# The ends of the two cross-attention layers in a transformer kernel on eight cores: another order of the steps on four engines, and the first MLP product with its high parts first

## The chip, the cores and the metric

The kernel runs on the 8 cores of one Trainium2 chip. Every core computes two of the 16 batch entries, with its own copy of the weights loaded from HBM, and no core waits for another. The time of a run is that of the slowest core, in microseconds (us) on the device. A core has five engines with their own instruction streams: PE (TensorE, matrix products), DVE (VectorE), ACT (ScalarE), POOL (GpSimd) and SP (SyncE, which here only issues DMAs). They wait for one another by semaphores.

## What is computed

Block 0 is a self-attention with 16 heads of 64 on x (z) and the context (u), followed by a norm over the model axis. Then come two cross-attention layers with 16 heads of 128 onto the same context, each with one appended bias key and value, and an MLP:

```python
def _forward(x, xf_1, xf_2, ...):
    h = _layer_norm(x, ln1_scale, ln1_offset)
    x = x + _cross_attention(h, xf_1, wq1, bq1, wk1, bk1, wv1, bv1, wo1, bo1, bias_k1, bias_v1)
    h = _layer_norm(x, ln2_scale, ln2_offset)
    x = x + _cross_attention(h, xf_2, wq2, bq2, wk2, bk2, wv2, bv2, wo2, bo2, bias_k2, bias_v2)
    h = _layer_norm(x, ln_mlp_scale, ln_mlp_offset)
    return x + jax.nn.gelu(h @ w_fc1 + b_fc1, approximate=False) @ w_fc2 + b_fc2
```

The width is 256, a sequence has 128 positions, the MLP is 1024 wide, and all is float32.

## The kernel before

**Products in three passes.** A matrix product of float32 precision is made from rounded operands: each operand is split into a high part (hi, rounded) and a low part (lo, what is left), and PE adds hi by lo, lo by hi and hi by hi (`three_pass`, lines 146 to 148). One such product of 256 columns is one row of the timeline. Weights come as 128 x 1024 pieces: SP loads one into one of four `raw` buffers, ACT writes its high part (`split`, line 479), and the low part is made by DVE (columns 0 to 448, line 692) and by GpSimd (the other 576, line 417). The lists SPLIT_... and PIECES set the order of pieces, which all engines keep.

**Jobs.** K and V projections of the cross attention don't depend on x, only on the context, so they are fill work for PE: `project` makes job K j or V j (two heads each, 12 products) into one of two PSUM banks in turn, and a job may start when the bank of the job before last has been evacuated (`wait_emptied`) and its weight piece is split (`wait_split`). ACT evacuates K (line 506) and the query Q (line 513), DVE evacuates V (line 717). A query job of layer ly needs the normed input of that layer.

**The end of a layer** (n = ly + 1 counts the norms; norm 0 stands ahead of layer 0 and is written elsewhere). DVE adds the attention's output to X, one half for each batch entry, and makes mean and variance `mv` (line 736). ACT takes the root (`norm_std`, line 529), with the function table loaded before. DVE makes the reciprocal and `xn` (lines 741, 744; the buffer is named pTA in the trace). PE transposes xn in four 128 x 128 blocks (`normed_transposes`, line 1017), kt 0 into bank AUX, kt 1 into TB[0]. `scale_offset` scales half 0 on DVE and half 1 on ACT (hT, in the trace pTB; lines 749 and 534), and casts it to its high part (hT_hi, in the trace q0h; lines 752 and 537). DVE then makes the low part of half 0 (line 754) and, in `normed_low`, that of half 1 (line 759); each raises `hT_lo_ready`. Between the layers PE has the five jobs BETWEEN = k3, v3, k4, v4, k5 of layer 1, three ahead of the transposes and two behind them, and the pieces kv(1,5) and kv(1,6) (SPLIT_BETWEEN) are split; k5 is the first user of kv(1,5), k6 that of kv(1,6). Behind the five jobs PE goes on with layer 1: query 0, then v5, scores of head 0, query 1, k6.

**GpSimd's bias addition** (`add_bias`, line 423): the output bias of the layer, loaded by SP over both entries, is added to X once xn has been made of it. DVE's additions of the next layer's output to X wait for it, and so does SP's next bias load.

**The MLP** has four chunks of 256: PE makes chunk j's two halves of 128 hidden rows into the halves of bank j, ACT applies Gelu and casts, DVE makes the low part, and PE multiplies with the second weight. At the end of layer 1 PE has no fill jobs; it runs warm-up products (`keep_warm`, line 1024) around the transposes.

Of the kernel before, what the change touches and what calls it, by code (L numbers as in the profile page):

```python
# [27 lines left out]
P = 128  # L28
# [3 lines left out]
KT = L // P  # L32
# [3 lines left out]
LAYERS = 2  # L36
# [120 lines left out]
def build(nc, d, out):  # L157
    with ExitStack() as ctx:
# [91 lines left out]
        def flat(tile):  # L250
            return tile.rearrange("p b l -> p (b l)")
# [150 lines left out]
        def _(pool):  # L402
# [16 lines left out]
            def add_bias(n):  # L419

                pool.wait_ge(out_bias_in, 16 * B * (n + 1))
                pool.wait_ge(xn_ready, B * (n + 1))
                pool.tensor_tensor(flat(X[:]), flat(X[:]), flat(out_bias[:]), ALU.add).then_inc(bias_added, 1)

            def bias_k(ly):
# [37 lines left out]
        def _(act):  # L463
# [154 lines left out]
            for ly in range(LAYERS):  # L618
# [31 lines left out]

                load_table(ACT.Sqrt)
                evac_next = iter(job for job in (BETWEEN if ly == 0 else []) if job[0] == "K")
                if ly == 0:
                    evac(next(evac_next))
                norm_std(ly + 1)
                if ly == 0:
                    for piece in SPLIT_BETWEEN:
                        split(piece)
                    evac(next(evac_next))
                scale_offset(ly + 1)  # L660
                for job in evac_next:
                    evac(job)
                if ly == LAYERS - 1:
# [15 lines left out]
        def _(dve):  # L679
# [184 lines left out]
            for ly in range(LAYERS):  # L864
# [28 lines left out]
                norm_rows(ly + 1)  # L893
                if ly == 0:
                    evac(next(evac_next))
                    split(SPLIT_BETWEEN[0])
                scale_offset(ly + 1)
                normed_low(ly + 1)
                if ly == 0:
                    evac(next(evac_next))  # L900
# [12 lines left out]
        def _(pe):  # L913
# [201 lines left out]
            for ly in range(LAYERS):  # L1115
# [22 lines left out]
                        head_output(ly, h - 4)  # L1138
                fill = iter(BETWEEN if ly == 0 else [])
                if ly == 0:  # L1140
                    for _ in range(3):
                        project(next(fill))
                else:

                    keep_warm(WARM_NORM)
# [19 lines left out]
            for j in range(MLP_CHUNKS):  # L1165
                wait_split(pe, ("mlp", j))
                hi, lo = hi_lo(("mlp", j))
                for i in range(2):
                    for kt in range(KT):
                        pe.wait_ge(hT_lo_ready, KT * LAYERS + kt + 1)  # L1170
                        cut = slice(256 * kt + P * i, 256 * kt + P * i + P)
                        ins = three_pass(pe, banks[j][:, 256 * i:256 * i + 256], hi[:, cut], lo[:, cut], hT_hi[:, kt], hT_lo[:, kt],
                                         kt == 0, kt == KT - 1)
                ins.then_inc(fc1_done, 1)
            for j in range(MLP_CHUNKS):
                second(j)
# [83 lines left out]
```

## Time and profile before

| | us |
|---|---|
| median of 3 runs | 262.13 (261.67 to 262.37) |
| profiled execution, its own time | 261.61 |
| its span, slowest core | 259.8 |
| span of the eight cores | 257.8 to 259.8 |
| busy on core 0: PE, DVE, ACT, POOL | 247.3, 189.4, 189.0, 96.6 |

The span runs from the first to the last instruction of a core; a run's own time has 1.8 us more around it. A row of the timeline gives the start, the length, the engine, the line of the kernel, what is written and read, and in brackets how long the engine had been idle and whose work released it. Successive products overlap in the records, so a product of 0.28 us is followed by the next after 0.12 us. The granted clock is a share of TensorE's full clock of 2.4 GHz; its other level is half of it.

### The profile page before, as it was taken

The page shows a single profiled execution, that of the slowest core. Times are in us where ns is not written, and L with a number is a line of the kernel's source. Part 1 is how long each engine was busy: PE and PEld are TensorE (multiplying, and loading weights), DVE is VectorE, ACT ScalarE, POOL GpSimd, SP SyncE. Part 2 cuts the span into 40 slices and gives each one's busy share as a digit, 9 for nine tenths or more (in the row PEclk, how much of TensorE's full clock was granted, in tenths as well). Part 3 has the DMA queues.
Part 4 walks back from the last instruction along what each step waited for, and adds up shares of the span by engine and source line. Part 5 has one row for each costly group of instructions (what it writes and reads, how often), then busy time and mean ns, then how long its engine had stood idle before and what let it go on. Part 6 is the DMA issues. An engine that isn't in the chain of part 4 may idle for free.

```text
span 259.8 us, 5740 instructions; the slowest of 8 cores (257.8 to 259.8 us)
## 1 busy us (share of the span) xinstructions
PE 247.3 (95%) x1966; PEld 221.8 (85%) x1966; DVE 189.4 (73%) x449; ACT 189.0 (73%) x493; POOL 96.6 (37%) x82
## 2 busy tenths in 40 slices
PE   6699999999999999999999999999699999999895
PEld 6678878787787787889899999999699999998795
DVE  2469896967678896559577888986937899985631
ACT  4579985877669877557977878766568899865480
POOL 2265552444134561524542232622625264600100
PEclk9799999999999999999999999999979999999999
DMA  6997436534020342435673622644724366200001
GB/s 142 274 226 230 136 118 162 45 111 132 0 82 3 122 124 81 126 120 163 160 245 85 161 85 83 186 139 110 174 81 161 86 201 209 38 0 0 3 1 40
DMA packets 10076, 30.18 MB, mean 116 GB/s; under 512 B 1120, under 2 KB 2880, under 8 KB 10048
## 3 DMA queue, kind: packets, MB, share of 16 engines
q1 hardware_dynamic: 9616, 28.25, 38.4%
q10 hardware_dynamic: 432, 1.57, 2.5%
q8 instruction: 16, 0.26, 0.4%
q14 instruction: 12, 0.10, 0.2%
HBM read 29.54 MB, written 0.28 MB: 115 GB/s over the span
## 4 chain that ended last, share of the span: by engine, by line
PE 68%; DVE 11%; ACT 9%; issue 7%; DMA 2%; POOL 1%; SPq 0%; ACTq 0%; DVEq 0%
PE bank L146 16%; PE bank L148 13%; PE bank L147 13%; PE bank L1000 6%; PE bank L970 6%; PE bank L985 5%; PE bank L1126 3%; ACT v_sb L630 3%; PE bank L1045 2%; DMA u_raw<-in_u 2%; PE bank L1036 2%; ACT av_hi L624 2%; DVE av_lo L767 2%; DVE v_sb L779 1%; ACT long_hi L479 1%
## 5 line engine op out<-in xcount | busy, mean ns | idle before, releaser
L417 POOL TENSOR_TENSOR short_lo<-raw,short_hi 128x576 fp32r<-128x576 f32 (+1 forms) x34 | 48.8, 1438 | 57.2 <-ACT short_hi L479 57.2
L417 POOL TENSOR_TENSOR long_lo<-raw,long_hi 128x576 fp32r<-128x576 f32 x17 | 25.2, 1483 | 39.7 <-ACT long_hi L479 39.4
L479 ACT ACTIVATE short_hi<-raw 128x1024 fp32r<-128x1024 f32 (+1 forms) x34 | 34.3, 1011 | 1.5 <-DMA raw<-in_w_halves 1.5
L630 ACT ACTIVATE v_sb<-bank,c_nmax 128x129 f32<-128x129 f32 x64 | 23.0, 366 | 14.1 <-DVE c_nmax L876 13.8
L692 DVE TENSOR_TENSOR short_lo<-raw,short_hi 128x448 fp32r<-128x448 f32 (+1 forms) x34 | 27.5, 810 | 3.3 <-ACT short_hi L479 3.3
L443 POOL TENSOR_TENSOR pB<-pB,rsumB 128x512 f32<-128x512 f32 x16 | 17.0, 1062 | 34.7 <-DVE pA L816 34.7
L146 PE MATMUL bank<-q0h,long_hi 128*128 128x256 f32 x64 | 20.8, 325 | 2.5 <-DVE v_sb L717 2.3
L779 DVE TENSOR_SCALAR v_sb<-v_sb,c_rsum 128x128 f32<-128x128 f32 x64 | 21.4, 376 | 1.1
L571 ACT ACTIVATE pA<-bank,nmaxA 128x256 f32<-128x256 f32 x32 | 14.9, 471 | 9.4 <-DVE nmaxA L803 9.2
L803 DVE TENSOR_REDUCE nmaxA<-bank 128x2 f32<-128x512 f32 x16 | 11.0, 689 | 13.7 <-PE bank L970 13.6
L506 ACT ACTIVATE k_sb<-bank,small 128x256 f32<-128x256 f32 x32 | 13.5, 474 | 9.9 <-PE bank L148 9.8
L1126 PE MATMUL bank<-k_sb,v_sb 128*128 128x129 f32 x128 | 20.2, 281 | 0.2
L1045 PE MATMUL bank<-v_sb 128*128 128x128 f32 x128 | 19.5, 274 | 0.0
L146 PE MATMUL bank<-c_lo,short_hi 128*128 128x256 f32 x64 | 19.1, 299 | 0.0
L146 PE MATMUL bank<-short_lo,c_hi 128*128 128x256 f32 x64 | 18.9, 295 | 0.0
L146 PE MATMUL bank<-long_lo,av_hi 128*128 128x256 f32 x64 | 18.5, 288 | 0.2 <-DVE av_lo L767 0.2
L624 ACT ACTIVATE av_hi<-bank,small 128x256 fp32r<-128x256 f32 x32 | 15.3, 478 | 4.3 <-PE bank L1045 4.3
L148 PE MATMUL bank<-short_hi,c_hi 128*128 128x256 f32 x64 | 18.4, 287 | 0.0
L147 PE MATMUL bank<-short_hi,c_lo 128*128 128x256 f32 x64 | 18.3, 286 | 0.0
L767 DVE SCALAR_TENSOR_TENSOR av_lo<-bank,small,av_hi 128x256 fp32r<-128x256 f32 x32 | 15.3, 479 | 4.0 <-ACT av_hi L624 3.6
L147 PE MATMUL bank<-q0h,long_lo 128*128 128x256 f32 x64 | 18.1, 283 | 0.0
L148 PE MATMUL bank<-q0h,long_hi 128*128 128x256 f32 x64 | 18.0, 282 | 0.0
(162 smaller groups left out, 874.1 us busy)
## 6 DMA issues: line engine op xcount, KB each, us to landing
raw<-in_w SPq DMA_DIRECT2D x47, 512.0 KB, 4.1
raw<-in_w_halves SPq DMA_DIRECT2D x4, 256.0 KB, 5.4
v_sb<-shift_dram ACTq DMA_DIRECT2D x2, 512.0 KB, 5.9
u_raw<-in_out_biases SPq DMA_DIRECT2D x6, 128.0 KB, 8.3
shift<-shift_dram SPq DMA_DIRECT2D x1, 512.0 KB, 6.1
shift<-shift_dram ACTq DMA_DIRECT2D x1, 512.0 KB, 6.6
X<-in_x SPq DMA_DIRECT2D x1, 256.0 KB, 3.0
u_raw<-in_u SPq DMA_DIRECT2D x1, 256.0 KB, 5.8
```

What stands on the lines that cost most here:

```text
L146: pe.matmul(out, w_hi, m_lo, start=start, stop=False, skip_group_check=skip)
L147: pe.matmul(out, w_lo, m_hi, start=False, stop=False, skip_group_check=skip)
L148: return pe.matmul(out, w_hi, m_hi, start=False, stop=stop, skip_group_check=skip)
L417: pool.tensor_tensor(lo[:, cut], raw_of(piece)[:, cut], hi[:, cut].bitcast(F32), ALU.subtract).then_inc(split_lo_pool, 1)
L479: act.activation(hi[:, cut], raw_of(piece)[:, cut], ACT.Copy).then_inc(split_hi_act, 1)
L624: act.activation(half_of(av_hi, u), weighted(u), ACT.Identity, bias=param(ly, BIAS_V, h - 4, 1)).then_inc(av_hi_ready, 1)
L630: ins = act.activation(cp[u % 3][:, b, :], SB[u % 2][:, 256 * b:256 * b + P + 1], ACT.Exp, bias=c_nmax[:, u % 3, b:b + 1], accum_out=c_sum ...
L692: dve.tensor_tensor(lo[:, cut], raw_of(piece)[:, cut], hi[:, cut].bitcast(F32), ALU.subtract).then_inc(split_lo_dve, 1)
L767: dve.scalar_tensor_tensor(half_of(av_lo, u), weighted(u), param(ly, BIAS_V, h - 4, 1), half_of(av_hi, u).bitcast(F32), ALU.add, ALU.subtr ...
L779: ins = dve.tensor_scalar(row, row, c_rsum[:, i, b:b + 1], None, ALU.mult)
L1045: ins = pe.matmul(weighted(u)[:, P * b:P * b + P], v_sb[:, b, P * (h - 3):P * (h - 3) + P], cpT[u % 2][:, b, :], start=True, stop=True)
L1126: ins = pe.matmul(SB[u % 2][:, 256 * b:256 * b + P + 1], q_sb[u % 2][:, b, :], k_sb[:, h - 1, b, :], start=True, stop=True)
```

## The change

On ACT, between the layers, `norm_std` comes ahead of the evacuation of k3, kv(1,5)'s split stays ahead of `scale_offset`, the evacuation of k4 comes behind `scale_offset`, and kv(1,6)'s split behind that. At the end of layer 1 there are no such jobs, so ACT's order is the same there. On DVE kv(1,5)'s low part moves from ahead of the three steps of half 0 to behind them. On PE two jobs in place of three stand ahead of the transposes. On GpSimd the bias addition waits in addition for both low parts of hT, at all three norms. In the MLP's first product PE makes, for each chunk, the four products with hT's high part of kt 0, the four of kt 1, and then the four with the low parts; it waits for each high part, then for each low part. The products are the same twelve. No transfer is added or removed.

```diff
--- before.py
+++ after.py
@@ -420,6 +420,8 @@
 
                 pool.wait_ge(out_bias_in, 16 * B * (n + 1))
                 pool.wait_ge(xn_ready, B * (n + 1))
+
+                pool.wait_ge(hT_lo_ready, KT * (n + 1))
                 pool.tensor_tensor(flat(X[:]), flat(X[:]), flat(out_bias[:]), ALU.add).then_inc(bias_added, 1)
 
             def bias_k(ly):
@@ -650,14 +652,14 @@
 
                 load_table(ACT.Sqrt)
                 evac_next = iter(job for job in (BETWEEN if ly == 0 else []) if job[0] == "K")
+                norm_std(ly + 1)
                 if ly == 0:
                     evac(next(evac_next))
-                norm_std(ly + 1)
+                    split(SPLIT_BETWEEN[0])
+                scale_offset(ly + 1)
                 if ly == 0:
-                    for piece in SPLIT_BETWEEN:
-                        split(piece)
                     evac(next(evac_next))
-                scale_offset(ly + 1)
+                    split(SPLIT_BETWEEN[1])
                 for job in evac_next:
                     evac(job)
                 if ly == LAYERS - 1:
@@ -893,8 +895,9 @@
                 norm_rows(ly + 1)
                 if ly == 0:
                     evac(next(evac_next))
+                scale_offset(ly + 1)
+                if ly == 0:
                     split(SPLIT_BETWEEN[0])
-                scale_offset(ly + 1)
                 normed_low(ly + 1)
                 if ly == 0:
                     evac(next(evac_next))
@@ -1138,7 +1141,7 @@
                         head_output(ly, h - 4)
                 fill = iter(BETWEEN if ly == 0 else [])
                 if ly == 0:
-                    for _ in range(3):
+                    for _ in range(2):
                         project(next(fill))
                 else:
 
@@ -1165,12 +1168,17 @@
             for j in range(MLP_CHUNKS):
                 wait_split(pe, ("mlp", j))
                 hi, lo = hi_lo(("mlp", j))
-                for i in range(2):
-                    for kt in range(KT):
-                        pe.wait_ge(hT_lo_ready, KT * LAYERS + kt + 1)
-                        cut = slice(256 * kt + P * i, 256 * kt + P * i + P)
-                        ins = three_pass(pe, banks[j][:, 256 * i:256 * i + 256], hi[:, cut], lo[:, cut], hT_hi[:, kt], hT_lo[:, kt],
-                                         kt == 0, kt == KT - 1)
+                for kt in range(KT):
+                    pe.wait_ge((hT0_hi_ready, hT1_hi_ready)[kt], LAYERS + 1)
+                    for i in range(2):
+                        cut, half = slice(256 * kt + P * i, 256 * kt + P * i + P), banks[j][:, 256 * i:256 * i + 256]
+                        pe.matmul(half, hi[:, cut], hT_hi[:, kt], start=kt == 0 and i == 0, stop=False, skip_group_check=True)
+                        pe.matmul(half, lo[:, cut], hT_hi[:, kt], start=False, stop=False, skip_group_check=True)
+                for kt in range(KT):
+                    pe.wait_ge(hT_lo_ready, KT * LAYERS + kt + 1)
+                    for i in range(2):
+                        cut, half = slice(256 * kt + P * i, 256 * kt + P * i + P), banks[j][:, 256 * i:256 * i + 256]
+                        ins = pe.matmul(half, hi[:, cut], hT_lo[:, kt], start=False, stop=kt == KT - 1, skip_group_check=True)
                 ins.then_inc(fc1_done, 1)
             for j in range(MLP_CHUNKS):
                 second(j)
```

DVE from the last statistics of layer 0 on, before. pTA is xn, pTB is hT, q0h its high or low part, v_sb<-bank a V evacuation, short_lo<-raw a weight piece's low part:

```order
L736 BN_AGGR mv<-stats 128x2 [waits stats_ready] x2
L741 RECIPROCAL rstd<-std 128x2 [waits std_ready]
L744 TENSOR_SCALAR pTA<-X,mv,rstd 128x256 [waits rstd_ready]
L744 TENSOR_SCALAR pTA<-X,mv,rstd 128x256
L717 TENSOR_TENSOR v_sb<-bank,shift 128x2x256 [waits shift_in0,av_done,proj_done]
L692 TENSOR_TENSOR short_lo<-raw,short_hi 128x448 [waits split_hi_act]
L749 TENSOR_SCALAR pTB<-bank,small 128x256 [waits hT_done]
L752 CAST q0h<-pTB 128x256 [waits hT0_ready]
L754 TENSOR_TENSOR q0h<-pTB,q0h 128x256 [waits hT0_hi_ready]
L759 TENSOR_TENSOR q0h<-pTB,q0h 128x256 [waits hT1_hi_ready]
L717 TENSOR_TENSOR v_sb<-bank,v_sb 128x2x256 [waits shift_in1,av_done,proj_done]
```

and of the change:

```order
L738 BN_AGGR mv<-stats 128x2 [waits stats_ready] x2
L743 RECIPROCAL rstd<-std 128x2 [waits std_ready]
L746 TENSOR_SCALAR pTA<-X,mv,rstd 128x256 [waits rstd_ready]
L746 TENSOR_SCALAR pTA<-X,mv,rstd 128x256
L719 TENSOR_TENSOR v_sb<-bank,shift 128x2x256 [waits shift_in0,av_done,proj_done]
L751 TENSOR_SCALAR pTB<-bank,small 128x256 [waits hT_done]
L754 CAST q0h<-pTB 128x256 [waits hT0_ready]
L756 TENSOR_TENSOR q0h<-pTB,q0h 128x256 [waits hT0_hi_ready]
L694 TENSOR_TENSOR short_lo<-raw,short_hi 128x448 [waits split_hi_act]
L761 TENSOR_TENSOR q0h<-pTB,q0h 128x256 [waits hT1_hi_ready]
L719 TENSOR_TENSOR v_sb<-bank,v_sb 128x2x256 [waits shift_in1,av_done,proj_done]
```

The low part of kv(1,5) moved behind three of the four hT steps.

ACT in the same place, before. k_sb<-bank is a K evacuation (two rows), short_hi<-raw a weight piece's high part, std the root:

```order
L469 ACTIVATE warm<-eps 128x1
L506 ACTIVATE k_sb<-bank,small 128x2x128 [waits s_done,proj_done]
L506 ACTIVATE k_sb<-bank,small 128x2x128
L529 ACTIVATE std<-mv,eps 128x2 [waits mv_ready]
L479 ACTIVATE short_hi<-raw 128x1024 [waits proj_done,raw_in1]
L479 ACTIVATE short_hi<-raw 128x1024 [waits proj_done,raw_in2]
L506 ACTIVATE k_sb<-bank,small 128x2x128 [waits s_done,proj_done]
L506 ACTIVATE k_sb<-bank,small 128x2x128
L534 ACTIVATE pTB<-bank,small 128x256 [waits hT_done]
L537 ACTIVATE q0h<-pTB 128x256 [waits hT1_ready]
L506 ACTIVATE k_sb<-bank,small 128x2x128 [waits s_done,proj_done]
L506 ACTIVATE k_sb<-bank,small 128x2x128
```

and of the change:

```order
L471 ACTIVATE warm<-eps 128x1
L531 ACTIVATE std<-mv,eps 128x2 [waits mv_ready]
L508 ACTIVATE k_sb<-bank,small 128x2x128 [waits s_done,proj_done]
L508 ACTIVATE k_sb<-bank,small 128x2x128
L481 ACTIVATE short_hi<-raw 128x1024 [waits proj_done,raw_in1]
L536 ACTIVATE pTB<-bank,small 128x256 [waits hT_done]
L539 ACTIVATE q0h<-pTB 128x256 [waits hT1_ready]
L508 ACTIVATE k_sb<-bank,small 128x2x128 [waits s_done,proj_done]
L508 ACTIVATE k_sb<-bank,small 128x2x128
L481 ACTIVATE short_hi<-raw 128x1024 [waits proj_done,raw_in2]
L508 ACTIVATE k_sb<-bank,small 128x2x128 [waits s_done,proj_done]
L508 ACTIVATE k_sb<-bank,small 128x2x128
```

The root moved ahead of the first K evacuation, one weight piece and the second K evacuation behind the two hT steps.

PE at the start of the MLP, one chunk, before. q0h stands for both parts of hT here:

```order
L1024 MATMUL bank<-mean_w,ones 128x128 x4
L146 MATMUL bank<-q0h,short_hi 128x256 [waits hT_lo_ready,split_lo_pool,split_lo_dve]
L147 MATMUL bank<-q0h,short_lo 128x256
L148 MATMUL bank<-q0h,short_hi 128x256
L146 MATMUL bank<-q0h,short_hi 128x256 [waits hT_lo_ready]
L147 MATMUL bank<-q0h,short_lo 128x256
L148 MATMUL bank<-q0h,short_hi 128x256
L146 MATMUL bank<-q0h,short_hi 128x256 [waits hT_lo_ready]
L147 MATMUL bank<-q0h,short_lo 128x256
L148 MATMUL bank<-q0h,short_hi 128x256
```

and of the change:

```order
L1027 MATMUL bank<-mean_w,ones 128x128 x4
L1175 MATMUL bank<-q0h,short_hi 128x256 [waits hT0_hi_ready,split_lo_pool,split_lo_dve]
L1176 MATMUL bank<-q0h,short_lo 128x256
L1175 MATMUL bank<-q0h,short_hi 128x256
L1176 MATMUL bank<-q0h,short_lo 128x256
L1175 MATMUL bank<-q0h,short_hi 128x256 [waits hT1_hi_ready]
L1176 MATMUL bank<-q0h,short_lo 128x256
L1175 MATMUL bank<-q0h,short_hi 128x256
L1176 MATMUL bank<-q0h,short_lo 128x256
L1181 MATMUL bank<-q0h,short_hi 128x256 [waits hT_lo_ready]
L1181 MATMUL bank<-q0h,short_hi 128x256
L1181 MATMUL bank<-q0h,short_hi 128x256 [waits hT_lo_ready]
```

The first product waits for a high part now, and the ones that read a low part come last.

## Rows read from the trace of the kernel before

**Rows 1.** Spans and mean granted clock by core.
```profile
core 0: 259.8 us, clock 0.987
...
core 4: 257.8 us, clock 1.000
core 5: 259.3 us, clock 0.987
```

**Rows 2.** Timeline of core 0, PE: start, us, instruction, idle before and releaser.
```profile
182.83 0.60 PE L1017 MATMUL bank<-small,pTA 128*128 128x128 f32 x4
...
184.67 0.28 PE L146 MATMUL bank<-c_lo,short_hi 128*128 128x256 f32 x1
...
185.97 0.28 PE L148 MATMUL bank<-c_hi,short_hi 128*128 128x256 f32 x1
188.23 0.36 PE L146 MATMUL bank<-q0h,long_hi 128*128 128x256 f32 x1 [1.98 <-DVE v_sb L717]
```

**Rows 3.** The same view of core 0 ahead of the MLP, all engines.
```profile
243.28 1.27 POOL L423 TENSOR_TENSOR X<-X,u_raw 128x512 f32<-128x512 f32 x1 [15.69 <-DVE pTA L744]
...
243.46 1.28 PE L1024 MATMUL bank<-mean_w,ones 128*128 128x128 f32 x10
...
244.14 0.56 DVE L752 CAST q0h<-pTB 128x256 fp32r<-128x256 f32 x1
...
245.30 0.35 PE L146 MATMUL bank<-q0h,short_hi 128*128 128x256 f32 x1 [0.56 <-DVE q0h L754]
```

**Rows 4.** Clock in 40 slices; busy us by engine, clock, DMA: core 0, core 5.
```profile
PEclk9799999999999999999999999999979999999999
...
189.00:193.00 4.00, 4.00 (x23) 4.00 (x22) 1.26 (x3) 3.02 (x5) 0.76 (x1) 0.57 0.40 131
...
189.00:193.00 4.00, 3.94 (x34) 3.98 (x35) 1.36 (x3) 2.92 (x5) 0.00 (x0) 1.00 0.39 134
```

**Rows 5.** Timeline of core 4 around its first query of layer 1.
```profile
187.54 0.36 PE L146 MATMUL bank<-q0h,long_hi 128*128 128x256 f32 x1 [1.98 <-DVE v_sb L717]
...
188.54 0.48 ACT L513 ACTIVATE v_sb<-bank,small 128x256 f32<-128x256 f32 x1 [2.10 <-PE bank L148]
...
192.59 0.52 PEld L1126 LDWEIGHTS bank<-k_sb,v_sb 128*128 128x128 f32 x4 [0.32 <-ACT v_sb L513]
```

**Rows 6.** Timeline of core 0, DVE at the end of layer 0.
```profile
180.13 0.30 DVE L736 BATCH_NORM_AGGREGATE mv<-stats 128x2 f32<-128x6 f32 x2
...
181.47 0.74 DVE L744 TENSOR_SCALAR pTA<-X,mv,rstd 128x256 f32<-128x256 f32 x2
...
184.09 0.53 DVE L749 TENSOR_SCALAR pTB<-bank,small 128x256 f32<-128x256 f32 x1
184.66 0.96 DVE L752 CAST q0h<-pTB 128x256 fp32r<-128x256 f32 x1
185.65 1.38 DVE L754 TENSOR_TENSOR q0h<-pTB,q0h 128x256 fp32r<-128x256 f32 x1
...
187.29 0.68 DVE L717 TENSOR_TENSOR v_sb<-bank,v_sb 128x512 f32<-128x512 f32 x1
187.90 0.61 DVE L692 TENSOR_TENSOR short_lo<-raw,short_hi 128x448 fp32r<-128x448 f32 x1
```

**Rows 7.** The cast at the first norm, core 0, DVE.
```profile
120.73 0.30 DVE L752 CAST q0h<-pTB 128x256 fp32r<-128x256 f32 x1
```

**Rows 8.** Timeline of core 0, POOL at the end of layer 0.
```profile
182.26 3.21 POOL L417 TENSOR_TENSOR short_lo<-raw,short_hi 128x576 fp32r<-128x576 f32 x2 [5.58 <-ACT short_hi L479]
185.43 1.33 POOL L423 TENSOR_TENSOR X<-X,u_raw 128x512 f32<-128x512 f32 x1
```

**Rows 9.** Timeline of core 0, ACT at the end of layer 0.
```profile
180.21 0.84 ACT L506 ACTIVATE k_sb<-bank,small 128x256 f32<-128x256 f32 x2 [1.90 <-PE bank L148]
180.94 0.29 ACT L529 ACTIVATE std<-mv,eps 128x2 f32<-128x2 f32 x1
181.12 2.01 ACT L479 ACTIVATE short_hi<-raw 128x1024 fp32r<-128x1024 f32 x2
```

## The prediction

> **What bounds the kernel now.** I read the spans of the cores first, because the time is that of the slowest: core 0 has 259.8 us at a granted clock of 0.987, core 4 has 257.8 at 1.000, core 5 has 259.3 [rows 1]. Times here are core 0's unless another is named. Then the page's shares: PE is busy for 95% of the span, so what can be won is PE's pauses, PE's clock, and nothing else. The timeline of PE shows where the pauses are: one at the end of layer 0 of the cross attention, 1.98 us ahead of the first query projection of layer 1, released by DVE's v_sb [rows 2], and one of 0.56 us ahead of the MLP, released by DVE's low part [rows 3]. The third view is the clock: in the 40 slices it is below 9 only in the second and in the thirtieth, 188.4 to 194.9 us, and between 189 and 193 us core 0 has 0.57, most of it at the lower of the two levels (1.2 GHz), while core 5 has 1.00 [rows 4]; PE had just paused for those 1.98 us. The price of that fall: from the first query projection to the end core 0 needs 259.8 - 188.23 = 71.6 us, core 4, which kept its clock, 257.8 - 187.54 = 70.3 us, so 1.3 us [rows 1, 2, 5]. Core 1 is the only other core that fell there.
>
> **Who makes PE wait at the layer's end.** DVE. Its list there is: second mv, rstd, xn twice, the v3 job's v_sb, the weight low part, three steps on the first half of hT, the low part of the second half, v4's v_sb, and only then does PE's Q start [rows 2, 6]. Two of them are stretched because GpSimd works on SBUF at the same time: the cast of hT takes 0.96 us against 0.30 at the first norm, where GpSimd was idle [rows 6, 7]; it ends 0.15 after GpSimd's second split (182.26 + 3.21 = 185.47). The low part behind it takes 1.38 us and ends 0.27 after GpSimd's bias addition (185.43 + 1.33 = 186.76) [rows 6, 8].
>
> **The square root first.** mv is complete at 180.13 + 0.30 = 180.43, the root starts at 180.94 because the k3 evacuation stands ahead of it from 180.21 [rows 6, 9]. It can now start at about 180.46: 0.48 earlier. rstd and xn follow as before (root to xn 0.53, both xn 0.74), so xn is complete at 180.99 + 0.74 = 181.73. The evacuation of k3 moves to 180.7 to 181.5. Its bank is wanted by k4, and k4 is now behind the transposes, at 182.05: covered by half a us.
>
> **Transposes behind two jobs.** A k job is 12 products 0.118 apart (k5 from 184.67 to 185.97 is 11 steps), so with k4 taken out v3's last product is issued at 182.83 - 1.41 = 181.42 [rows 2]. The transposes start there on the first xn, wait for the second, and leave PE free at 182.05 (181.73, plus 0.3 for the last two with their hand-over). That is a new pause of about 0.25 us, and hT is complete nearly 1.0 us earlier than now. k4 and v4 then run to 182.05 + 2 x 1.45 = 184.9.
>
> **Weight split behind the first half.** DVE: v3's v_sb from 181.65, next step 0.60 later (as from 187.29 to 187.90), scaled half 182.25 to 182.8; it reads PSUM, and its 0.53 at 184.09 was not stretched though GpSimd ran. ACT splits kv(1,5) from 181.4 to 182.45, as the first of the pair that takes 2.01 now, so GpSimd's low part of it runs from 182.54 for 1.43 (an estimate: the pair takes 3.21, with a DVE step let in between) to 183.97 [rows 8, 9]. So the cast still meets GpSimd: it ends about 184.12, not 185.62. The low part behind it meets nobody now, since the bias addition is held until all low parts are ready: 0.42 us, 184.15 to 184.55. Then kv(1,5)'s low part on DVE, 0.6 us without a collision, ready at 185.1; the second half's low part, 0.35 to the next step, to 185.45; v4's v_sb to 186.05 [rows 6].
>
> **The added waits.** k5's projection needs kv(1,5), which was ready 0.5 us before its start and is now late: 185.1 plus 0.15 for the hand-over gives 185.25 against 184.9 on PE, a new pause of 0.35 us. k5 takes 1.45 and Q can start at **186.75 instead of 188.23**, with everything it needs (hT_lo 185.45, v4's bank 186.05) there. Behind Q stands v5, which wants k5's bank: ACT has it evacuated at 187.75, some 0.3 us after Q's products. The bias addition on GpSimd has behind it only layer 1's first weight split, whose high part ACT makes after the table load, some 3 us later; SP's next bias load waits for it, behind many weight loads. At the first norm the addition already stands behind the splits and the low parts; nothing changes. kv(1,6)'s hi part moves behind the k4 evacuation, to 184.5 to 185.55, GpSimd's part to 185.6 to 187.05, DVE's to about 187.6. Its user k6 comes about 2 us later.
>
> The weak step is who takes SBUF first, the cast or GpSimd. Bounds from the same rows: if the cast and the low part both go first, GpSimd's split ends at about 184.95 and k5 starts at 185.1 (Q 186.6); if only the cast does, the low part ends 184.97 and Q is at 187.15. I take 186.75, since GpSimd's start (182.54) is 0.28 ahead of the cast's (182.82). In the Trainium skill the page "SBUF — State Buffer", section "Who interferes with whom", states that VectorE and GpSimd hold a shared port pair for a whole instruction and that issue order decides who is blocked. The stretched 0.96 and 1.38 agree with it; were it a sharing of bandwidth instead, the cast would be lengthened less and Q would come up to 0.3 us earlier still.
>
> **Does it reach the end?** Behind the first Q the path of an undisturbed core is ACT's: query evacuated at 188.54, table load, weight split, exp, next query, and for that PE's second scores at 192.59 wait [rows 5]. ACT's query evacuation moves by the full 1.48. PE's own path moves by 1.2 (v5 waits 0.3 for k5's bank), but it is the earlier of the two there, so it bounds the gain from below, and I take 1.45. There no wait is tied to a fixed time: the later pauses are DVE and ACT steps that all shift.
>
> **MLP, high parts first.** PE starts at 245.30, on DVE's low part [rows 3]. Now it needs only the cast. This takes 0.56 now, since GpSimd's addition runs from 243.28 to 244.55; without it 0.30 [rows 7], so 244.44, and PE could follow at once. The ten warm-up passes have their last issue at 243.46 + 10 x 0.116 = 244.62, so PE starts at 244.62: **0.68 us earlier**. Eight products on the high parts (0.96 us) cover both low parts (ready by about 245.25, needed at 245.58) and ACT's half. From there PE is gapless to the end but for the last pieces, the Gelu steps lie beside it with several us to spare. The bias addition, now after 245.3, is wanted only by the last two additions of DVE, some 10 us later.
>
> **The sum.** Cores that kept their clock lose 1.45 + 0.68 = 2.1 us: core 5 goes from 259.3 to 257.2. Cores 0 and 1 also lose the 1.3, if PE's pauses of 0.25, 0.35 and 0.3 us in place of 1.98 don't let the clock fall: 256.4. The slowest core is then core 5: 259.8 to 257.2, 2.6 us less. The profiled execution took 261.61 around its span of 259.8, so 259.0; the median of the runs, 262.13, lies 0.5 above it, so **259.5 us**.
>
> **Rivals.**
> 1. *The clock still falls.* For: two of eight cores fell after the pause. Against: behind the 0.56 us ahead of the MLP, and everywhere else after the second slice, core 0's clock stays at 9 (90% or more) [rows 3, 4]. The price is 1.3 us in a core: cores 0 and 1 end at 257.7 (260.0 us in the runs), core 5 if it is hit at 258.5 (260.8). In the Trainium skill the page "TensorE: Matmul & The Clock Gate", section "A second HAM failure mode: psum-queue depth-cycling", tells of a kernel in which frequent short pauses between groups of matmuls made the clock swing between its two levels; the change makes three short pauses out of one long, so this rival gets its chance. No row of this trace shows a fall after short pauses alone.
> 2. *Most of the layer-end gain stays behind*, because DVE meets GpSimd at two more steps; only the root's 0.48 arrives, the pause stays long and the clock falls: 259.8 - 0.48 - 0.68 = 258.6, so 260.9.
> 3. *Changing between halves costs.* In the new MLP order PE changes the half of the bank 8 times for each chunk instead of 2. If each change cost what a first product costs more than the ones after it (0.36 against 0.28 in length at 188.23 and 185.97, so 0.08), 6 more changes x 4 chunks x 0.08 = 1.9 us would be given back: 261.4, no difference. Against: k5 changes halves in its middle, and its 11 steps are 1.30 us, 0.118 each, with no room for it [rows 2].
> 4. *Slower: k5 held by the second split.* If DVE comes to kv(1,5)'s low part only after GpSimd has begun kv(1,6)'s at 185.6 (I have 184.55, so 1.05 us to spare), it waits to 187.05 and ends at about 187.5. k5 starts at 187.65, Q at 189.15, 0.9 us later than now, PE pauses 2.7 us and the clock falls everywhere: core 5 at 259.3 + 0.9 + 1.3 - 0.7 = 260.8, so 263.1.
>
> **Chances.** Forecast (258.7 to 260.1) 0.66; rival 1, 0.12; rival 2, 0.09; rival 3 or MLP gain alone, 0.04; rival 4, 0.05; better than 258.7 0.04. The range from 258.4 to 261.0 leaves out rivals 3 and 4 and little else. What a measurement can tell from no change is 0.3%, 0.8 us: faster (below 261.3) 0.88, same 0.07, slower 0.05.
>
> **What would show it.** Right: the root about 0.03 us behind mv; the cast about 1.3 us long but ended 1.5 us earlier relative to mv; hT's low part at 0.42; two PE pauses under 0.5 us ahead of the first Q; clock 1.00 in all cores at 187 to 193; PE's MLP start 0.2 us behind the cast. Wrong: a pause over 1 us ahead of k5 or v5; a start-to-start over 0.12 in the MLP; a new stretch at 1.2 GHz; layer 1 longer than before from Q to the MLP.

## The result

The changed kernel takes **259.56 us** (median of 4 runs, 259.11 to 259.95) where the kernel before, run beside it, took 262.25 (261.67 to 262.63). The ratio is 0.989, with a 95% interval of 0.987 to 0.991: faster by about 2.7 us, or 1.1%. The forecast was 259.5. One run of e2 (287.73 us) and one of e6 (287.16), in which four cores had a granted clock of 0.81 to 0.88, are left out of every median and mean below.

The profiled execution took 259.95 us. Its spans by core, to be laid beside [rows 1]; the columns are the span and the mean granted clock:

```profile
core 0: 257.0 us, clock 1.000
...
core 2: 258.2 us, clock 0.993
...
core 5: 256.1 us, clock 1.000
core 6: 257.3 us, clock 0.987
```

Six of the eight cores end between 256.1 and 257.2 us. The slowest is core 2, and what it lacks, it lacked before the change comes into play: it has its mean and variance of layer 0 at 182.03 us, where core 5 of before, the latest then, had them at 180.95. So the two ends of the layers are read from mv on, not from the start. The clock row of the page (core 2's here), which had a second 7 in the thirtieth slice [rows 4], has only the one near the start now:

```profile
PEclk9979999999999999999999999999999999999999
```

The timeline of core 2, PE, at the end of layer 0 (start, us, instruction, idle before and releaser), beside [rows 2]:

```profile
183.37 0.76 PE L1020 MATMUL bank<-small,pTA 128*128 128x128 f32 x4
...
183.88 0.36 PE L146 MATMUL bank<-c_lo,short_hi 128*128 128x256 f32 x1
...
186.68 0.27 PE L148 MATMUL bank<-short_hi,c_hi 128*128 128x256 f32 x1
187.05 0.39 PE L146 MATMUL bank<-c_lo,short_hi 128*128 128x256 f32 x1
...
188.59 0.28 PE L146 MATMUL bank<-q0h,long_hi 128*128 128x256 f32 x1
...
189.77 0.35 PE L146 MATMUL bank<-short_lo,c_hi 128*128 128x256 f32 x1 [0.31 <-ACT k_sb L508]
```

The transposes come at 183.37, k4's first product at 183.88, k5's at 187.05, the first query projection at 188.59. From the start of mv (182.03) that is 6.56 us, against 188.23 - 180.13 = 8.10 before. The pause of 1.98 us is gone; in its place there are one of 0.25 ahead of k5 (186.68 + 0.12 to 187.05) and one of 0.31 ahead of v5, on ACT's evacuation of k5. DVE in the same stretch, beside [rows 6]:

```profile
182.03 0.30 DVE L738 BATCH_NORM_AGGREGATE mv<-stats 128x2 f32<-128x6 f32 x2
...
182.90 0.74 DVE L746 TENSOR_SCALAR pTA<-X,mv,rstd 128x256 f32<-128x256 f32 x2
...
184.15 0.54 DVE L751 TENSOR_SCALAR pTB<-bank,small 128x256 f32<-128x256 f32 x1
184.72 1.28 DVE L754 CAST q0h<-pTB 128x256 fp32r<-128x256 f32 x1
186.04 0.43 DVE L756 TENSOR_TENSOR q0h<-pTB,q0h 128x256 fp32r<-128x256 f32 x1
186.38 0.62 DVE L694 TENSOR_TENSOR short_lo<-raw,short_hi 128x448 fp32r<-128x448 f32 x1
...
187.25 0.69 DVE L719 TENSOR_TENSOR v_sb<-bank,v_sb 128x512 f32<-128x512 f32 x1
```

The low part behind the cast takes 0.43 us, not 1.38; but the cast takes 1.28 us, longer than before. ACT and POOL, beside [rows 9] and [rows 8]:

```profile
182.37 0.29 ACT L531 ACTIVATE std<-mv,eps 128x2 f32<-128x2 f32 x1 [2.16 <-DVE mv L738]
182.57 0.82 ACT L508 ACTIVATE k_sb<-bank,small 128x256 f32<-128x256 f32 x2
183.28 1.06 ACT L481 ACTIVATE short_hi<-raw 128x1024 fp32r<-128x1024 f32 x1
...
186.31 1.06 ACT L481 ACTIVATE short_hi<-raw 128x1024 fp32r<-128x1024 f32 x1
```

```profile
184.42 1.43 POOL L417 TENSOR_TENSOR short_lo<-raw,short_hi 128x576 fp32r<-128x576 f32 x1 [5.83 <-ACT short_hi L481]
187.45 1.43 POOL L417 TENSOR_TENSOR short_lo<-raw,short_hi 128x576 fp32r<-128x576 f32 x1 [1.59 <-ACT short_hi L481]
188.83 1.66 POOL L425 TENSOR_TENSOR X<-X,u_raw 128x512 f32<-128x512 f32 x1
```

The root starts 0.34 us behind the start of mv instead of 0.81. GpSimd's part of kv(1,5) starts at 184.42, 0.30 ahead of the cast, and ends at 185.85; the cast ends 0.15 later, at 186.00. GpSimd's bias addition, at 188.83, stands behind its part of kv(1,6). Ahead of the MLP, beside [rows 3], all engines of core 2:

```profile
241.12 0.29 ACT L531 ACTIVATE std<-mv,eps 128x2 f32<-128x2 f32 x1 [1.74 <-DVE mv L738]
...
242.71 1.28 PE L1027 MATMUL bank<-mean_w,ones 128*128 128x128 f32 x10
...
243.38 0.29 DVE L754 CAST q0h<-pTB 128x256 fp32r<-128x256 f32 x1
...
243.82 0.36 PE L1175 MATMUL bank<-q0h,short_hi 128*128 128x256 f32 x1
...
244.64 1.29 POOL L425 TENSOR_TENSOR X<-X,u_raw 128x512 f32<-128x512 f32 x1 [17.83 <-DVE q0h L761]
...
245.32 0.28 PE L1175 MATMUL bank<-q0h,short_hi 128*128 128x256 f32 x1
```

The root of the last norm and the second chunk's first product, in core 0 of before:

```profile
241.86 0.29 ACT L529 ACTIVATE std<-mv,eps 128x2 f32<-128x2 f32 x1 [1.74 <-DVE mv L736]
...
246.81 0.28 PE L146 MATMUL bank<-q0h,short_hi 128*128 128x256 f32 x1
```

The cast takes 0.29 us, the addition has moved behind it, and PE starts 2.70 us behind the root (243.82 - 241.12) where it was 245.30 - 241.86 = 3.44: 0.74 us won. It starts straight behind its ten warm-up passes, 0.15 us after the cast's end (243.67).

### The profile page after: what moved, and what is told of

The parts are those of the page before. It is cut to its first block, busy times and chain, and to the rows that moved or that the text cites. A ratio compares the mean times of both kernels' runs of the same rounds, so it can differ in the third digit from the quotient of the medians.

```text
span 258.2 us, 5740 instructions; the slowest of 8 cores (256.1 to 258.2 us)
## 1 busy us (share of the span) xinstructions
PE 246.9 (96%) x1966; PEld 220.3 (85%) x1966; DVE 187.7 (73%) x449; ACT 188.8 (73%) x493; POOL 97.0 (38%) x82
## 4 chain that ended last, share of the span: by engine, by line
PE 69%; DVE 11%; ACT 8%; issue 6%; DMA 3%; SPq 1%; POOL 1%; ACTq 0%
PE bank L146 15%; PE bank L148 12%; PE bank L147 12%; PE bank L1003 6%; PE bank L973 6%; PE bank L988 5%; PE bank L1129 3%; DMA raw<-in_w 3%; PE bank L1048 2%; PE bank L1039 2%; ACT v_sb L632 2%; ACT av_hi L626 2%; DVE av_lo L769 2%; DVE v_sb L781 1%; ACT long_hi L481 1%
## 5 line engine op out<-in xcount | busy, mean ns | idle before, releaser
L481 ACT ACTIVATE long_hi<-raw 128x1024 fp32r<-128x1024 f32 x17 | 18.0, 1062 | 0.0
L147 PE MATMUL bank<-c_hi,short_lo 128*128 128x256 f32 x64 | 18.0, 281 | 0.0
```

The lines of the kernel that those rows point to most:

```text
L147: pe.matmul(out, w_lo, m_hi, start=False, stop=False, skip_group_check=skip)
L481: act.activation(hi[:, cut], raw_of(piece)[:, cut], ACT.Copy).then_inc(split_hi_act, 1)
```

## Three measures, and all kernels in one table

The spread of the cores at the start (they come to mv of layer 0 up to 2.9 us apart, in e3) hides differences of a few tenths. These three measures don't depend on it, and agree among the eight cores of one execution to about 0.15 us, apart from the fallen clock: **Q**, from the start of mv of layer 0 to the first query projection of layer 1; **layer 1**, from that mv to the mv of the last norm; **MLP**, from the root of the last norm to PE's first MLP product. "Fallen" counts the cores of the profiled execution whose clock was under 1.00 between 182 and 198 us, and "mean span" is taken over all cores and runs. The row of before has the profiled execution's measures and the median of the runs beside the changed kernel; in the runs beside the experiments it was 262.0 to 262.4. e1 to e4, e5 to e8, and e9 with e10 ran on three chips, so their times are compared by the ratio to the runs of before beside them. Only the intervals of e2 and e8 lie apart from the changed kernel's. What separates the others from it are the three measures, each seen in all eight cores.

| kernel | us, median | ratio to before, interval | Q | layer 1 | MLP | fallen | mean span |
|---|---|---|---|---|---|---|---|
| before | 262.25 | | 8.10 | 60.2 (61.4 where fallen) | 3.44 | 2 of 8 | 259.1 to 259.3 |
| the change | 259.56 | 0.989 (0.987 to 0.991) | 6.54 | 58.7 | 2.71 | 0 | 256.7 |
| e1 layer ends only | 260.07 | 0.992 (0.990 to 0.995) | 6.54 | 58.7 | 3.44 | 0 | 257.3 |
| e2 MLP only | 261.38 | 0.997 (0.9954 to 0.9985) | 8.10 | 60.2 (61.4) | 2.71 | 5 of 8 | 258.5 |
| e3 no new wait | 259.58 | 0.990 (0.988 to 0.992) | 6.54 | 58.7 | 2.98 | 0 | 256.8 |
| e4 earlier split on ACT | 258.41 | 0.986 (0.984 to 0.988) | 6.18 | 58.4 | 2.71 | 0 | 256.1 |
| e5 three jobs | 259.88 | 0.991 (0.989 to 0.993) | 7.02 | 59.2 | 2.71 | 0 | 257.1 |
| e6 root second | 259.10 | 0.989 (0.986 to 0.991) | 6.65 | 58.8 | 2.70 | 0 | 256.5 |
| e7 DVE's split ahead | 258.88 | 0.989 (0.986 to 0.991) | 6.18 | 58.4 | 2.71 | 0 | 256.4 |
| e8 warm pause | 261.49 | 0.998 (0.9965 to 0.9995) | 8.11 | 60.2 | 3.44 | 0 | 258.7 |
| e9 e4 and e7 | 258.58 | 0.984 (0.980 to 0.988) | 6.18 | 58.4 | 2.71 | 0 | 256.2 |
| e10 e4 and first norm | 258.73 | 0.985 (0.982 to 0.988) | 6.17 | 58.4 | 2.71 | 0 | 256.1 |

## Experiments: where the time came from

### The layer ends alone, the MLP alone

The layer ends alone is the changed kernel with the old loop of the first MLP product and

```diff
-                pool.wait_ge(hT_lo_ready, KT * (n + 1))
+                if n < LAYERS:
+                    pool.wait_ge(hT_lo_ready, KT * (n + 1))
```

> The changed kernel with the MLP part undone: the first MLP product in the old order (three passes for each half and kt), and GpSimd's bias addition of the last norm without the new wait. The layer-end edits stay. Theory (two separate gains, 1.45 us at the end of layer 0 and 0.7 us at the MLP): the time from mv of layer 0 to the first query projection is 6.55 us as in the changed kernel (8.10 before), the root of the last norm to PE's MLP start is 3.44 us as before, and the time is about 260.3 us, 0.7 above the changed kernel. Rival (the gain is mostly the clock that no longer falls): 259.7 us, since the clock stays up here too.

The MLP alone is the kernel before with the new loop and this wait for the last norm only (`if n == LAYERS`).

> The kernel before with the MLP part alone: the new order of the first MLP product, and GpSimd's addition of the last norm behind the low parts. Theory: root of the last norm to PE's MLP start 2.70 us instead of 3.44, first query projection still 8.10 us behind mv with a PE pause of 1.98 us, some cores at the lower clock behind it, time 0.7 us under before, about 261.5 us. Rival (a change of half costs inside the MLP): start-to-start of the products over 0.12 us in the MLP and no gain, 262.2 us.

Both came out as the theory had them in the measures: e1 has Q 6.54 and MLP 3.44, e2 has Q 8.10 and MLP 2.71. The times are 260.07 us, between theory (260.3) and rival (259.7), and 261.38. The gains are separate and nearly add up in the mean span: e1 takes 2.0 us off it, clock included, e2 0.8, both together 2.5. e2 also ran with the old pause, and shows what the pause does to the clock: five of its eight cores had fallen. Two of them, the window's last columns being clock, DMA share and GB/s; core 0 first, then core 1:

```profile
182.00:198.00 16.00, 13.96 (x104) 13.51 (x102) 11.23 (x19) 10.91 (x26) 7.05 (x5) 0.89 0.50 139
```

```profile
182.00:198.00 16.00, 13.70 (x114) 13.15 (x113) 11.04 (x22) 11.34 (x30) 8.93 (x6) 1.00 0.40 137
```

Core 0 needs 61.39 us from mv to mv, core 1 60.23, with the same pause of 1.98 us in both. So a fall costs 1.2 us.

### Is it the pause that lets the clock fall?

```diff
                 for job in fill:
                     project(job)
+                if ly == 0:
+                    keep_warm(7)
```

> The kernel before with seven warm-up products (14 passes, 1.65 us) in PE's pause of 1.98 us ahead of the first query of layer 1; nothing else. It keeps PE at work without moving the query. Theory (the pause is what lets the clock fall, in about a quarter of the cores, for 1.2 us each): query still 8.10 us behind mv, clock 1.00 in all cores from 182 to 198 us, mv to mv of the last norm 60.2 us in all eight cores, the mean span of the cores 0.35 us under before and the time 0.5 us under, 261.7 us. Rival (the fall has another cause, such as the chip's power): cores at 0.89 in that stretch remain, 262.2 us.

In core 0 of e8, the warm-up products and the query projection on PE:

```profile
185.41 1.72 PE L1024 MATMUL bank<-mean_w,ones 128*128 128x128 f32 x14
187.55 0.36 PE L146 MATMUL bank<-q0h,long_hi 128*128 128x256 f32 x1 [0.42 <-DVE v_sb L717]
```

The query isn't moved, PE's pause is 0.42 us, and no core falls: mv to mv is 60.2 to 60.3 in all eight. The runs without a trace show it by the mean clock over the whole span, though not one by one: a dip near the start alone gives 0.987 (core 5 of before), the fall with a shorter such dip the same (core 0), and only the fall with a dip as long as core 5's gives less (core 1, 0.980). So a count of the cores under 0.985 finds a part of the fallen ones. In the 12 runs of e8 none of 96 cores was under 0.985, against 18 of 128 in the runs of before beside it. The mean span is 0.4 us under before, the median 0.5. So the clock's part of the result is 0.4 to 0.5 us, and the pause causes it. In the traces the new pauses of 0.25 and 0.31 us let no core fall, nor does the 0.52 of e5 below. Among the runs of e1, which has these pauses too, one core of 48 had 0.980 and a span of 259.5 us (the run of 261.27); it has no trace, so whether it fell there stays open. None of the changed kernel's 32 was under 0.986. No trace has a pause between 0.6 and 1.9 us at this place. The page "TensorE: Matmul & The Clock Gate" of the Trainium skill, section "A second HAM failure mode: psum-queue depth-cycling", on which rival 1 leaned, tells of a swinging clock under frequent short pauses; no trace here shows one.

### GpSimd's new wait

```diff
                 pool.wait_ge(xn_ready, B * (n + 1))
-
-                pool.wait_ge(hT_lo_ready, KT * (n + 1))
```

> The changed kernel without GpSimd's new wait for the low parts, at all three norms; all else as changed. Theory as the prediction had it (the wait keeps the addition off DVE's low part at the end of layer 0): the low part behind the cast grows from 0.43 to about 1.4 us, the query comes 0.9 us later, 260.4 us. Rival (ACT's later split of kv(1,6) already holds GpSimd there, so the wait does nothing at the end of layer 0): the query still 6.55 us behind mv, and only at the MLP the cast grows from 0.29 to 0.56 us, PE's start by 0.2 us: 259.8 us.

The prediction's reading fell. POOL of core 0 in e3, without the wait, and its cast and MLP start:

```profile
182.35 1.43 POOL L417 TENSOR_TENSOR short_lo<-raw,short_hi 128x576 fp32r<-128x576 f32 x1 [5.83 <-ACT short_hi L479]
185.39 1.43 POOL L417 TENSOR_TENSOR short_lo<-raw,short_hi 128x576 fp32r<-128x576 f32 x1 [1.61 <-ACT short_hi L479]
186.77 1.66 POOL L423 TENSOR_TENSOR X<-X,u_raw 128x512 f32<-128x512 f32 x1
```

```profile
238.98 0.30 ACT L529 ACTIVATE std<-mv,eps 128x2 f32<-128x2 f32 x1 [1.73 <-DVE mv L736]
...
240.39 1.27 POOL L423 TENSOR_TENSOR X<-X,u_raw 128x512 f32<-128x512 f32 x1 [15.66 <-DVE pTA L744]
...
241.25 0.56 DVE L752 CAST q0h<-pTB 128x256 fp32r<-128x256 f32 x1
...
241.96 0.36 PE L1173 MATMUL bank<-q0h,short_hi 128*128 128x256 f32 x1
```

At the end of layer 0 the addition stands behind kv(1,6)'s low part with or without the wait, since ACT now makes that piece's high part late; Q is 6.54. The wait works at the last norm alone, where nothing stands ahead of the addition: there the cast takes 0.56 us without it and MLP 2.98. So of the 0.74 us at the MLP 0.46 are the new order of the products (3.44 to 2.98) and 0.27 the wait on top of it (2.98 to 2.71). What the wait alone would give under the old order wasn't run.

## Experiments: which of the layer-end edits does what

### DVE's weight split behind the half

The edit of DVE's order is undone:

```diff
-                scale_offset(ly + 1)
                 if ly == 0:
                     split(SPLIT_BETWEEN[0])
+                scale_offset(ly + 1)
                 normed_low(ly + 1)
```

> The changed kernel with DVE's low part of kv(1,5) ahead of the three steps of half 0 again. DVE and GpSimd are then released by the same high part. Theory (DVE starts 0.05 us sooner and gets through first): its low part takes 0.6 us, the cast still waits for GpSimd, k5 has no pause, and the query waits for v4's evacuation, 6.4 us behind mv; 259.4 us. Rival (GpSimd is first): the low part takes 2 us, half 1's low part then meets kv(1,6) on GpSimd, the query comes 8.0 us behind mv, 261.0 us.

Q is 6.18 in place of 6.54, and mv to mv 58.4 in place of 58.7: this edit of the change **costs 0.36 us**. The theory's 6.4 rested on a wait for v4's evacuation; this ends at 186.56 (185.88 + 0.68), ahead of the query at 186.93, which PE reaches without a pause. DVE and POOL of core 0 in e7:

```profile
183.09 0.62 DVE L694 TENSOR_TENSOR short_lo<-raw,short_hi 128x448 fp32r<-128x448 f32 x1
183.63 0.54 DVE L751 TENSOR_SCALAR pTB<-bank,small 128x256 f32<-128x256 f32 x1
184.21 0.96 DVE L754 CAST q0h<-pTB 128x256 fp32r<-128x256 f32 x1
185.20 0.43 DVE L756 TENSOR_TENSOR q0h<-pTB,q0h 128x256 fp32r<-128x256 f32 x1
```

```profile
183.14 1.88 POOL L417 TENSOR_TENSOR short_lo<-raw,short_hi 128x576 fp32r<-128x576 f32 x1 [5.91 <-ACT short_hi L481]
```

One high part releases both engines. DVE starts 0.05 us sooner and takes its 0.62; GpSimd's 1.43 grows to 1.88. The page "SBUF — State Buffer" of the Trainium skill, section "Who interferes with whom", states that whoever issues first has the shared port pair for the whole instruction while the other is blocked, and that a DVE instruction with at most one SBUF input, outside the two-port modes, does not contend. The 1.88, which is 1.43 and most of DVE's 0.62, agrees, and so does the 0.54 of the scaled half, whose data come from PSUM, beside it. The cast, which waits for GpSimd in either order, now waits 0.96 in place of 1.28 with the split already done ahead of it. With the split behind it DVE stands still through most of the cast and splits later, and k5 waits.

### Two more edits, and one that was not undone

ACT's root is second again, behind k3's evacuation (e6), or PE has three jobs ahead of the transposes (e5):

```diff
-                norm_std(ly + 1)
                 if ly == 0:
                     evac(next(evac_next))
+                norm_std(ly + 1)
+                if ly == 0:
                     split(SPLIT_BETWEEN[0])
```

> The changed kernel with the evacuation of k3 ahead of the root again. Theory (the root is 0.48 us later, but ACT's split of kv(1,5) is then 0.25 us earlier, GpSimd with it, and the cast is held less long): query 6.7 us behind mv instead of 6.54, time 259.7 us. Rival (the root's delay goes through, as the prediction added it up): query 7.0 us behind mv, 260.0 us.

```diff
-                    for _ in range(2):
+                    for _ in range(3):
                         project(next(fill))
```

> The changed kernel with three jobs ahead of the transposes again instead of two. Theory (the edits overlap, because k5 waits for kv(1,5)'s low part either way): the transposes come 1.4 us later, but the cast no longer meets GpSimd, so DVE's low part of kv(1,5) is only 0.25 us later and the query is 6.85 us behind mv instead of 6.54; time about 259.9 us. Rival (the transposes' 1.0 us is the main part of the gain at the layer's end): query 7.5 us behind mv, 260.6 us.

In e6 the root is 0.47 us later (0.81 behind the start of mv, not 0.34), and Q only 0.11: 6.65. ACT's split of kv(1,5) is earlier instead, GpSimd is done sooner, and the cast takes 0.57. The median of 259.10 is not above the changed kernel's; 0.11 us is too little for it to show. In e5 Q is 7.02, between theory (6.85) and rival (7.5): the cast takes 0.30, GpSimd long being done, yet k5 waits 0.52 us for the split behind it:

```profile
187.18 0.36 PE L146 MATMUL bank<-c_lo,short_hi 128*128 128x256 f32 x1 [0.52 <-DVE short_lo L694]
```

The transposes start 3.01 us behind the start of mv in e5 (core 0) and 1.34 in the change. So their move is worth 0.48 us, not the 1.67 by which it brings them forward.

Undone one at a time, the layer-end edits change Q by 0.11 (root), 0.48 (jobs), -0.36 (DVE's split) and 0 us (wait). These are prices with all others in place, and they are far from adding up to 1.56. The fifth, on ACT, was undone in no run: kv(1,6)'s split and k4's evacuation behind `scale_offset`. The rows point to it. Before, GpSimd's two parts in a row ended at 185.47 and the cast 0.15 later, and the bias addition behind them held the low part to 187.03 [rows 6, 8]; in the change the second part starts at 187.45, behind all the hT steps. That it is the largest piece is argued from this, not shown.

### Taking the collision away

If the cast is long because GpSimd starts 0.3 us ahead of it, an earlier high part should free both. ACT has a pause of 2.16 us ahead of the root:

```diff
+                if ly == 0:
+                    split(SPLIT_BETWEEN[0])
                 norm_std(ly + 1)
                 if ly == 0:
                     evac(next(evac_next))
-                    split(SPLIT_BETWEEN[0])
```

> The changed kernel with ACT's split of kv(1,5) moved ahead of the root, into ACT's pause of 2.1 us before mv. Theory (the cast is lengthened by 1.0 us because GpSimd's part of kv(1,5) starts 0.3 us ahead of it): GpSimd is done before the cast, which takes 0.3 us; kv(1,5) is split before PE wants it, k5 starts without a pause, the query is 6.2 us behind mv, time 0.35 us under the changed kernel, 259.2 us. Rival (it collides with xn instead, or the split holds up the root since its piece comes late): xn over 0.74 us or the root later, and no gain or a loss: 259.6 us or more.

```profile
180.79 0.30 DVE L739 BATCH_NORM_AGGREGATE mv<-stats 128x2 f32<-128x6 f32 x2
...
183.49 0.29 DVE L755 CAST q0h<-pTB 128x256 fp32r<-128x256 f32 x1
183.81 0.42 DVE L757 TENSOR_TENSOR q0h<-pTB,q0h 128x256 fp32r<-128x256 f32 x1
184.16 0.62 DVE L695 TENSOR_TENSOR short_lo<-raw,short_hi 128x448 fp32r<-128x448 f32 x1
```

```profile
180.01 1.43 POOL L417 TENSOR_TENSOR short_lo<-raw,short_hi 128x576 fp32r<-128x576 f32 x1 [2.68 <-ACT short_hi L481]
```

GpSimd is done at 181.44, before xn is made; the cast takes 0.29 and k5 has no pause. Q is 6.18, 0.36 us less than the change, as expected. The median fell by 1.15 us, 258.41 against 259.56. Of that 0.4 is this, and 0.5 is that in its four runs the cores lay closer together (slowest less mean 0.5 us, against 1.0 in the change's); nothing shows that the edit does this, and nothing accounts for the last 0.2 to 0.3.

e9 has both that edit and e7's:

> The changed kernel with both: ACT's split of kv(1,5) ahead of the root, and DVE's low part of it ahead of the three steps of half 0. Theory (PE is the bound there once k5 has no pause: transposes, three jobs of 1.42 us): query 6.18 us behind mv as with either alone, mv to mv of the last norm 58.37 us, time 258.5 us. Rival (the two gains of 0.36 us add up): query 5.8 us behind mv, 258.1 us.

Both edits together give 6.18 again, not 5.8: PE has no pause left between the transposes and the query, so it is the bound there, as the theory had it (58.4 us from mv to mv, 258.58).

At the first norm e10 exchanges two lines of DVE, on top of e4:

```diff
             norm_rows(0)
+            split(next(split_next))
             evac(next(evac_next))
-            split(next(split_next))
             scale_offset(0)
```

> The changed kernel with ACT's split of kv(1,5) ahead of the root, and at the first norm DVE's low part of the third bridge piece ahead of the v evacuation, so that DVE starts it just before GpSimd does. Theory (at the first norm too the collision is decided by who starts first): that low part takes 0.62 us instead of 1.44, the scaled half starts 0.7 us earlier, PE's pause of 0.34 us ahead of the first query of layer 0 goes and that query comes 0.2 us earlier; time 258.2 us. Rival (the v evacuation, 0.6 us later, holds up v5's bank and gives the gain back): a new PE pause of 0.3 us ahead of v5 of layer 0, 258.5 us.

```profile
118.80 0.63 DVE L695 TENSOR_TENSOR short_lo<-raw,short_hi 128x448 fp32r<-128x448 f32 x1
118.84 1.86 POOL L417 TENSOR_TENSOR short_lo<-raw,short_hi 128x576 fp32r<-128x576 f32 x1 [3.38 <-ACT short_hi L481]
```

```profile
120.17 0.36 PE L146 MATMUL bank<-short_lo,c_hi 128*128 128x256 f32 x1 [0.16 <-DVE v_sb L720]
...
124.25 0.36 PE L146 MATMUL bank<-short_lo,c_hi 128*128 128x256 f32 x1 [0.31 <-ACT k_sb L508]
```

DVE goes through first there too, 0.63 us in place of 1.45, but v5 now waits 0.16 us for v4's evacuation and v6, behind the query, 0.31 for k6's. The first query comes 0.11 us earlier (6.30 behind that mv, 6.41 in e4), of which at most 0.05 reach the next layer-end mv: 63.80 us from mv to mv in the mean of the cores against 63.85, within their spread. The rival was right that the gain is given back, though only half of its pause stands ahead of v5.

## Why the prediction was right, and where it wasn't

- **What bounds it, and the pause.** Right. Q was forecast at 186.75 - 180.13 = 6.62 us and is 6.53 to 6.56. The single steps: root 0.48 us earlier (0.47); cast ended 3.99 us behind the start of mv (3.97); k5 at 5.12 (5.02); pauses of 0.25, 0.35 and 0.3 us (0.16, by which the time from the first transpose to the next job's first product is longer, 0.51 against 0.35 before, then 0.25 and 0.31).
- **The root first.** As an event right; but undone alone it is worth 0.11 us, since it also makes ACT's split later. The prediction listed it as 0.48 us earlier and never said what it is worth alone; rival 2, which did not happen, took it to arrive in full.
- **The weight split behind the first half.** Its events came as forecast, but the prediction put no price on the move and didn't see that it is a loss; e7 shows that it holds the query back by 0.36 us. The sum was right because it followed the timeline through all edits at once, with the cast blocked until 184.12 and kv(1,5) ready only at 185.1.
- **The added wait.** The statement that the addition "is held until all low parts are ready", and so the low part meets nobody, missed as a cause at the end of layer 0: ACT's later split of kv(1,6) does that (e3). The low part's 0.42 us was right (0.43).
- **Does it reach the end?** Right: of Q's 1.54 to 1.56 us 1.48 are found from mv to mv (60.21 to 58.73), where 1.45 was forecast. PE's weight loads for its second scores, by which it was read [rows 5], come 11.70 us behind the start of mv in core 2 (193.73) and 13.15 in core 4 of before, whose mv starts at 179.44.
- **MLP.** 0.68 us forecast, 0.74 measured: the ten warm-up passes take 1.11 us (242.71 to 243.82), not 1.16. By e3 0.46 of it is the order, 0.27 the wait.
- **The clock.** Right in kind: the fall is gone in all cores, rival 1 did not happen. Its price was 1.3 us, it is 1.2.
- **The sum.** 2.6 us were forecast, the medians differ by 2.7 and the slowest cores of the two profiled executions by 1.6. It rests on more than it said: cores 0 and 1 were to end at 256.4 and core 5 at 257.2, while the profiled execution's slowest ended at 258.2, because another core was late at the start. Over the runs this lateness is nearly the same before and after (slowest less mean 1.1 to 1.2 us beside e1 to e8, and 1.0), so it drops out of the medians. That part of the hit within 0.1 us is luck: beside e9 and e10 it was 1.6 us in before, and in e4's runs 0.5. In the mean span the parts are 1.5 at the layer's end, 0.74 at the MLP, and 0.4 for the clock, together 2.6, against 2.5 measured (259.2 to 256.7).
- **Rival 3**, a price for changing halves, did not happen: the first chunk's twelve products take 1.50 us to the next chunk's start (243.82 to 245.32, core 2), and 1.51 in the old order (245.30 to 246.81, core 0 of before).
- **Rival 4** needed DVE 1.05 us later than it came; it came at 186.38 with GpSimd's next part at 187.45, so 1.07 to spare.

## What to carry to other kernels

Cost a bundle of moved steps edit by edit as well as in one timeline: here a forecast within 0.1 us hid one edit that costs 0.36 us and one wait that does nothing at the end of layer 0. Where DVE and GpSimd share a source, look at which of the two is released first and what DVE has next: either DVE's part goes ahead of GpSimd's by hundredths of a us (e7), or GpSimd's is placed beside DVE steps that it doesn't lengthen (in e4 the additions of the layer's output and the statistics, 0.75 us each as in the change). And here a pause of 2 us on PE cost more than its length, in some of the cores and some of the runs; products that nobody reads, put into it, took 0.4 us off the mean span (e8).

## What the runs showed of the hardware that was not expected

A pause of 1.98 us doesn't always let the clock fall: 2 of 8 cores fell in the execution of before and 5 of 8 in that of e2, whose instructions are the same up to the last norm, 1.2 us each. What decides it in a core is open. And where DVE and GpSimd were both idle and waited for one high part, DVE was first in all eight cores, by 0.04 to 0.05 us, in e7 and at the first norm in e10; GpSimd's 1.43 us then became 1.85 to 1.88.
